# Second attention: the causal mask of one diagonal block as a product of 128 rows and columns

### What does this kernel compute?

```python
x = x + attn_a(layernorm(x)); x = x + ffn(layernorm(x))
# attn_b: 16 sequences, n = 512 tokens, H = 16 heads, dh = 8
scores = jnp.einsum('bhqd,bhkd->bhqk', q_rot, k_rot) / sqrt(dh)
scores = scores + decay_bias                      # -(|i - j| / xi) * gate, by head
causal = jnp.tril(jnp.ones((n, n), dtype=bool))
scores = jnp.where(causal, scores, -inf)
attn = softmax(scores); out = einsum('bhqk,bhkd->bhqd', attn, v) @ Wo.T
x = x + out; x = x + ffn(layernorm(x))
```

### What does the change do?

Where a bank holds one diagonal block, the four mask products of a group (two halves x two banks, 64 rows x 64 columns each) become two (one a bank), each of which multiplies the whole 128 x 128 identity `identb` by a 128 x 128 tile that has the two triangles on its diagonal and zeros beside them. The tiles `tri_q` and `tri_k` grow from 64 to 128 columns; the other groups read their triangles from them as before, in four products. The copy that makes `identb` moves ahead in GpSimd's set-up.

```diff
-        identb = sb("identb", [P, P], BF16)
...
-        tri_q = sb("tri_q", [P, SLOT], BF16)
-        tri_k = sb("tri_k", [P, SLOT], BF16)
+        identb = sb("identb", [P, P], BF16)
+        tri_q = sb("tri_q", [P, P], BF16)
+        tri_k = sb("tri_k", [P, P], BF16)
...
+                setup.add(nc.gpsimd.tensor_copy(identb[:], ident[:]))
...
-                    select_rows(tri_q[here, :], ALU.is_ge, MASKED, 0, [[-1, SLOT]], 1)
-                    select_rows(tri_k[here, :], ALU.is_ge, MASKED, 0, [[1, SLOT]], -1)
+                    select_rows(tri_q[here, here], ALU.is_ge, MASKED, 0, [[-1, SLOT]], 1)
+                    select_rows(tri_k[here, here], ALU.is_ge, MASKED, 0, [[1, SLOT]], -1)
...
-                setup.add(nc.gpsimd.tensor_copy(identb[:], ident[:]))
...
                     each = heads // 2
-                    for half, bank in ((0, 0), (0, 1), (1, 0), (1, 1)):
+                    if each == 1:
+                        for bank in range(2):
+                            first = 512 * bank + n_keys - P
+                            last = nc.tensor.matmul(out[:, first:first + P], identb[:], tri_q[:],
+                                                    start=False, stop=True, skip_group_check=True)
+                    for half, bank in ((0, 0), (0, 1), (1, 0), (1, 1)) if each > 1 else ():
...
-                                                tri_q[some, :].unsqueeze(1).to_broadcast([SLOT, each, SLOT]),
+                                                tri_q[some, some].unsqueeze(1).to_broadcast([SLOT, each, SLOT]),
...
-                    for half, bank in ((0, 0), (0, 1), (1, 0), (1, 1)):
+                    if len(form.exp_groups[g]) == 2:
+                        for h, _, col in form.exp_groups[g]:
+                            last = nc.tensor.matmul(out[:, col:col + P], identb[:], tri_k[:],
+                                                    start=False, stop=True, skip_group_check=True)
+                    for half, bank in ((0, 0), (0, 1), (1, 0), (1, 1)) if len(form.exp_groups[g]) > 2 else ():
...
-                                                tri_k[some, :].unsqueeze(1).to_broadcast([SLOT, len(cols), SLOT]),
+                                                tri_k[some, some].unsqueeze(1).to_broadcast([SLOT, len(cols), SLOT]),
...
```

### What did one profiled run look like?

One profiled execution on the slowest core, in us unless ns is written; L12 is line 12 of the kernel. 1 busy time (PEld: TensorE's weight loads), 2 busy tenths in 40 slices (PEclk: granted clock), 3 DMA queues, 4 the chain that ended last, 5 costly groups with the idle time before them and its releaser, 6 DMA issues.

```text
span 1832.7 us, 31960 instructions
## 1 busy us (share of the span) xinstructions
PE 1436.0 (78%) x12468; PEld 881.4 (48%) x12468; DVE 1032.6 (56%) x2063; ACT 723.0 (39%) x1013; POOL 874.4 (48%) x786
## 2 busy tenths in 40 slices
PE   4778588876628788988989889789989869996664
PEld 2446366654415444454544444345545535564553
DVE  4574636443397364646667776885646486422521
ACT  1332336222104353626355656445536243661111
POOL 3000346655434666656451122226666562764687
PEclk7769798898868898999999999999999989997787
DMA  4522244542331533424132122104244241443454
GB/s 98 160 71 70 67 100 105 129 119 41 106 65 50 110 72 75 106 38 104 32 66 60 54 60 59 44 23 124 64 85 100 36 101 19 98 94 75 93 110 61
DMA packets 165815, 143.87 MB, mean 79 GB/s; under 512 B 16865, under 2 KB 149154, under 8 KB 165666
## 3 DMA queue, kind: packets, MB, share of 16 engines
q1 hardware_dynamic: 120610, 108.24, 20.8%
q0 software_dynamic: 45056, 33.59, 13.3%
HBM read 73.28 MB, written 37.75 MB: 61 GB/s over the span
## 4 chain that ended last, share of the span: by engine, by line
PE 44%; DVE 19%; issue 14%; POOL 11%; ACT 4%; DMA 3%; SPq 3%; POOLq 0%; DVEq 0%; ACTq 0%
PE ps L1202 9%; PE ps L1056 6%; DVE s_mx L1460 6%; PE ps L1209 5%; PE ps L1170 5%; PE ps L1086 3%; POOL s_xg L799 3%; PE ps L1104 3%; POOL out L810 3%; PE ps L1177 2%; PE ps L1133 2%; SPq L908 2%; POOL x_from L810 2%; ACT s_gel L973 2%; DVE s_pos L1380 2%
## 5 line engine op out<-in xcount | busy, mean ns | idle before, releaser
L1460 DVE TENSOR_REDUCE s_mx<-ps 128x2 f32<-128x768 f32 (+3 forms) x384 | 428.8, 1130 | 173.7 <-PE ps L1094 171.5
L981 ACT ACTIVATE s_pT<-ps 128x1024 f32<-128x1024 f32 x352 | 346.6, 1022 | 117.1 <-PE ps L1113 106.4
L1202 PE MATMUL ps<-s_xgT,s_wexp 128*128 128x256 f32 (+1 forms) x768 | 275.3, 491 | 62.0 <-DVE s_eo L1499 25.0
L973 ACT ACTIVATE s_gel<-ps 128x512 f32<-128x512 f32 (+1 forms) x256 | 125.3, 491 | 458.8 <-PE ps L1202 340.5
L1484 DVE TENSOR_TENSOR s_hTe<-s_gel,ps 128x256 f32<-128x256 f32 (+1 forms) x192 | 97.5, 509 | 289.1 <-ACT s_gel L973 283.8
L810 POOL DMA_INDIRECT out<-s_eo,s_tokens x128 | 206.5, 1614 | 106.4 <-DVE s_eo L1499 69.7
L1086 PE MATMUL ps<-s_kT,s_qT 62*128 62x128 bf16 (+3 forms) x1280 | 154.0, 308 | 108.8 <-DVE s_mx L1460 40.3
L810 POOL DMA_INDIRECT x_from<-s_eo,s_tokens x96 | 157.0, 1636 | 142.7 <-DVE s_eo L1499 114.8
L1056 PE MATMUL ps<-s_pT,s_v 128*32 128x128 f32 (+3 forms) x2560 | 221.8, 436 | 0.2 <-ACT s_pT L981 0.2
L1202 PEld LDWEIGHTS ps<-s_xgT,s_wexp 128*128 128x128 f32 x768 | 144.5, 205 | 131.2 <-issue 59.2
L1104 PE MATMUL ps<-s_qT,s_kT 64*128 64x128 bf16 (+3 forms) x1280 | 143.1, 298 | 46.8 <-DVE s_mx L1460 29.7
(11 more groups left out here) (157 smaller groups left out, 2007.9 us busy)
## 6 DMA issues: line engine op xcount, KB each, us to landing
s_wexp<-w_exp SPq DMA_DIRECT2D x96, 384.0 KB, 3.5
s_qT<-s_parts SPq DMA_DIRECT2D x120, 128.0 KB
s_kT<-s_parts SPq DMA_DIRECT2D x120, 128.0 KB
s_xm<-x SPq DMA_DIRECT2D x16, 256.0 KB, 3.3
xn_first<-s_m_xn SPq DMA_DIRECT2D x16, 256.0 KB
xn<-s_m_xn SPq DMA_DIRECT2D x16, 256.0 KB
out<-s_xm SPq DMA_DIRECT2D x16, 256.0 KB
x<-x SPq DMA_DIRECT2D x1, 3072.0 KB, 13.0
```

The lines of the kernel that those rows point to most:

```text
L973: nc.scalar.activation(gel[:, nth % 2, 0:n_cols], slot(key)[:, 0:n_cols], ACT.Gelu)\
L981: last = nc.scalar.activation(pT[:, order.ring[key], :], here, ACT.Exp, scale=SCALE)
L1202: last = nc.tensor.matmul(out[:, N * part:N * part + n_cols], wexp[:, j % WEXP, part * FE + c * P:part * FE + (c + 1) * P], xgT[:, j % XGT ...
L1460: last = nc.vector.tensor_reduce(mx[:, t * H + h0:t * H + h0 + heads].rearrange("p (x a) -> p a x", a=2), here.rearrange("p (a x k) -> p a ...
```

### How fast was the old version?

| quantity | before |
|---|---|
| median of 3 runs | 1830.61 us (1826.83 to 1830.94) |
| profiled execution, own time | 1834.47 us |
| its span in the trace | 1832.7 us, 31960 instructions |
| TensorE matmul (PE) busy | 1436.0 us (78%), 12468 instructions |
| TensorE weight load (PEld) busy | 881.4 us (48%), 12468 instructions |
| VectorE (DVE) busy | 1032.6 us (56%) |
| GpSimd (POOL) busy | 874.4 us (48%) |
| ScalarE (ACT) busy | 723.0 us (39%) |
| chain that ended last, by engine | PE 44%, DVE 19%, issue 14%, POOL 11%, ACT 4% |
| granted TensorE clock, mean of the span | 0.894 |

### Faster or slower?

The kernel now needs 1.2% more time.

| quantity | before | after |
|---|---|---|
| median of 10 runs each | 1829.53 us (1823.99 to 1838.86) | 1851.42 us (1846.82 to 1855.68) |
| ratio after to before, 95% interval | | 1.0115 (1.0095 to 1.0135) |
| profiled execution, own time | 1834.47 us | 1850.45 us |
| its span | 1832.7 us | 1848.7 us |

What follows compares the result with a forecast made beforehand. The prediction took TensorE to bound the second attention: 384 groups at a mean 0.045 us add about 17 us, of which about 60%, some 10 us, reach the end, giving 1841 us, range 1828 to 1860 us.

Steps and rivals of the forecast that it cites:

- The old four products run two at a time, so two serial products are not cheaper: Mask groups: products on lower and upper 64 partitions run together, four masks in 0.06 us; two 128-row products run serially.
- About 0.03 us of weight load exposed: Joined mask products: besides 0.11 us for 2 x 128 columns at 2.4 GHz, about 0.03 us of weight load shows.
- Groups followed by a 64-row product: Mask groups with a 64-row product behind them: each was to lose 0.05 to 0.12 us on TensorE.
- Where a 128-row product follows, the switch was paid already: Mask groups with a 128-row product behind them: the switch was paid before, so each loses only 0 to 0.05 us.
- The mean of a group: Mean loss per mask group on TensorE: 0.045 us, which over 384 groups adds about 17 us.
- About 60% should reach the end: Of about 17 us added to TensorE, some falls into gaps waiting for VectorE or ScalarE; some 10 us reach the end.
- 768 products and loads fewer ease TensorE's queue: TensorE's queue: fewer instructions, hidden identity load and gaps absorb the rest, ending at 1829 us; chance of within 0.3%: 0.23.

### Why was the prediction right about the side and too small?

The forecast was 1841 us, some 10 us slower, with a range of 1828 to 1860 us; measured were 1851.42 us, 21.9 us slower. "Max groups" are those whose masks VectorE's row maxima wait for, "exp groups" those that ScalarE's exponential waits for.

**Main cause.** The change made the kernel 21.9 us slower because TensorE now turns from products of 64 rows to products of 128 rows inside each of 384 mask groups, and back behind the masks where a 64-row product follows; each turn leaves it about 0.10 us without streaming. Before, the mask products had 64 rows like the score products ahead of them, and their start followed 0.22 us after two 512-column scores, which is the streaming time of 512 columns at 2.4 GHz; now it follows after 0.31 us. Behind the masks, the two new products take 0.22 us to a 64-row product; four products of 64 rows and 128 columns, which stream as many columns, took 0.11 us there. With the masks as before and only one 8-column product of 128 rows put ahead of them, the kernel took 1880.2 us against 1830.2: the turns alone, almost without columns, cost more than the whole change; there both sides of every group pay, and the granted clock of the profiled execution was also a little lower (0.889, 0.894 before). With as many mask columns as the change streams, but in products of 64 rows, it took 1835.9 us against 1830.2. The columns are thus worth some 6 of the 22 us (4 to 10 by the interval) and the turns, by subtraction, the rest. With the new tiles and set-up but the old products it took 1832.1 us, the same as before within the interval.

The starts in the traces give the same order. An estimate over the 321 groups that something follows at once: 31 us for the turn in (0.096 us each), 11 us for the way back ahead of the 111 score products, 17 us for the columns (0.053 us each, from the kernel with 64-row products of 128 columns), less about 9 us ahead of the 101 whole-array products, where the turn that was due behind the masks before is saved. That is about 50 us, a third of it columns. Ahead of the products with 32 or 16 weight columns a turn was due before (0.15 us) and is due now (0.22 us, with twice the columns), so that only the turn in and the columns are new there.

The Trainium skill, on the page "TensorEngine Tiling (Array Packing)", section "Tiling Modes", says that changing the tiling mode, and not just the tile, drains TensorE. The traces agree and give a price that the page does not: 0.10 us a change, between 64-row and whole-array products, and from a whole-array product to one with 32 weight columns. The records do not show how this 0.10 us divides into emptying the array and loading the weights that could not be loaded ahead.

**"The old four products run two at a time, so two serial products are not cheaper": right.** Four products took 0.06 us ahead of a 64-row product; four with twice the columns took 0.11 us; two whole-array products of 128 columns take 0.12 us where a whole-array product follows and no turn is due. The Trainium skill's "TensorE: Matmul & The Clock Gate", section "Why this matters for your kernels", says that products of fewer rows in distinct row groups run at the same time; two 512-column scores in 0.22 us agree.

**"About 0.03 us of weight load exposed": this is the step that failed.** The forecast took two products of 128 rows as 0.11 us of columns and 0.03 us of weight load, 0.14 us in all, and leaned on a row of the kernel before in which four products of 128 rows hold the engine for 0.36 us, 0.09 us each. These four have 16 weight columns and are no whole-array products, and a 64-row product stands behind them, so that the row holds one whole turn. The last of the four by itself:

```profile
921.88 0.22 PE L1074 MATMUL ps<-s_identb,s_mparts 128*16 128x128 bf16 x1
922.07 0.39 PE L1104 MATMUL ps<-s_qT,s_kT 64*128 64x384 bf16 x4
```

It holds the engine for 0.19 us, the three before it for 0.17 us together (921.71 to 921.88), 0.056 us each, hardly more than their 128 columns at 2.4 GHz. So the row shows no load exposed at each product: the last product holds the engine 0.13 us longer than the others, ahead of the turn to 64 rows, and dividing by four spread this thin. The turn costs 0.10 us on the way in, which the forecast left out, and 0.10 us again ahead of a 64-row product. A second row showed it too: four masks took 0.06 us ahead of a 64-row product and 0.15 us ahead of a 128-row product, and this 0.09 us was read as a cost of the way out alone. Groups followed by a 64-row product were to lose 0.05 to 0.12 us and lost 0.24 us.

**"Where a 128-row product follows, the switch was paid already", so that the group loses 0 to 0.05 us: half right.** It nearly holds for a product that uses all 128 weight columns (0.06 us more, where 0 to 0.05 was forecast). The value product with 32 weight columns does not count as the same: 0.16 us more, and it stands behind most exp groups (94 of 128). The mean of a group was forecast as 0.045 us and 17 us in all; the starts give about 50 us.

**"About 60% should reach the end": too high.** 21.9 of 50 us is 44%. The rest went mostly into gaps. TensorE's time without a record in the profiled spans fell from 396.7 us (1832.7 - 1436.0) to 371.0 us (1848.7 - 1477.7): busy time rose by 41.7 us, idle time fell by 25.7, and the span grew by the remaining 16.0 (the profiled executions differ by a little less than the medians). That busy time rose by 41.7 and not 50 us is because TensorE's other products took some 10 us less, as the value products and one of the experts' (busy us, mean ns; before, then after) show:

```profile
L1056 PE MATMUL ps<-s_pT,s_v 128*32 128x128 f32 (+3 forms) x2560 | 221.8, 436 | 0.2 <-ACT s_pT L981 0.2
L1209 PE MATMUL ps<-s_wexp,s_hTe 128*128 128x128 f32 x1024 | 152.5, 304 | 12.3 <-DVE s_hTe L1484 12.0 <-DVE s_hTs L1484 0.2
...
L1056 PE MATMUL ps<-s_pT,s_v 128*32 128x128 f32 (+3 forms) x2560 | 218.2, 429 | 0.3 <-ACT s_pT L981 0.3
L1218 PE MATMUL ps<-s_wexp,s_hTe 128*128 128x128 f32 x1024 | 148.8, 299 | 11.7 <-DVE s_hTe L1493 11.6 <-DVE s_hTs L1493 0.2
```

The mean granted clock of the profiled execution was 0.903 after and 0.894 before. Executions of the kernel before that were recorded with the experiments lie between 0.887 and 0.907, so that no run shows whether the change raised it. The waits of TensorE in the kernel before (line waited for: us, times, longest):

```profile
PE ps L1086 <- DVE s_mx L1460: 40.3, 32, 6.7
PE ps L1086 <- ACT s_v L995: 32.7, 5, 6.8
```

and the same waits after:

```profile
PE ps L1086 <- DVE s_mx L1469: 36.0, 24, 5.9
...
PE ps L1086 <- ACT s_v L995: 26.7, 5, 8.5
```

A TensorE that comes later waits less for a slot that VectorE or ScalarE has to free (a slot is the two PSUM banks of a group); these two lines hold 10.3 of the 25.7 us. What its consumers lose is seen on their side. VectorE's and ScalarE's waits for masks over the whole span, before (L1094, L1113) and then after, by mask line (L1093 and L1115 are whole-array masks, L1099 and L1122 the groups of four products):

```profile
DVE s_mx L1460 <- PE ps L1094: 171.5, 111, 16.2
ACT s_pT L981 <- PE ps L1113: 106.4, 121, 8.7
...
DVE s_mx L1469 <- PE ps L1093: 138.6, 85, 4.8
...
DVE s_mx L1469 <- PE ps L1099: 52.2, 33, 16.3
...
ACT s_pT L981 <- PE ps L1122: 81.5, 109, 8.1
...
ACT s_pT L981 <- PE ps L1115: 56.3, 57, 6.7
```

VectorE waits 190.8 us (138.6 + 52.2) for max masks, against 171.5 us before; ScalarE waits 137.8 us (81.5 + 56.3) for exp masks, against 106.4 us. With the change in the max groups alone the kernel lost 9.6 us, in the exp groups alone 8.5 us: both kinds cost, and neither alone carries the loss.

**"768 products and loads fewer ease TensorE's queue", the forecast's strongest way to no slowdown: wrong.** Four products with their four loads ran in 0.06 us before, so their number was no limit; with half as many of them the group takes longer. The sum, 17 us at a share of 60%, was a term forecast too small (about 50 us) times a share forecast too large (44%). The two errors partly cancelled, and it is partly luck that the time lies inside the forecast range.

### What carries over to other kernels?

Count what a small product costs together with the shape of its neighbours, from start to start: four 64-row products amid 64-row products cost 0.06 us here, two whole-array products in the same place 0.32 us (0.10 in, 0.22 behind). Before small products are joined into larger ones, look whether they run side by side in halves of the array, and whether the joined product uses rows and columns like those before and behind it. Where the shape must change, put the products of one shape together, so that a turn is paid once and not once a group; no run here tried this.

### What did the runs show of the hardware?

- A product of 8 columns put between products of another shape cost TensorE about 0.2 us a group (0.10 on the way in, 0.11 back), as long as about 480 columns at 2.4 GHz; 384 of them cost 50 us of 1830.
- A turn is due between whole-array products and products with 32 weight columns too, although both use 128 rows: 0.22 us from two whole-array masks to the value product, 0.12 us to a product of 128 weight columns.
- No turn showed between score products of 62 rows and mask products of 64 rows: in most groups of the kernel before, the mask's start followed 0.22 us after 512 columns and 0.17 us after 384, within 0.02 us of the columns' time at 2.4 GHz (0.213 and 0.160 us).
